# A gated feed-forward layer merged into one stage, with its output stored tile by tile

## What was changed

Stage `gd` is dissolved into `gu`. The high parts of the down weight (`high`) get room that `gu` held as an unused spacer, and the low parts lie over three tiles that are no longer read by then (`normed`, `raw0`, `first`). In the last piece ScalarE casts four down tiles after each of the first three silus; VectorE makes all 12 subtractions ahead of the last piece's first product. TensorE goes straight on from the last up tile to the down product, which takes over the PSUM banks of the transposes. Its first eight `k` run as before over the four token tiles; the last four `k` are done token tile by token tile. Each token tile's addition is followed by a store of its own (256 KB).

```diff
+                def down(part):
+                    act.wait_ge(down_in, 16)
+                    for k in range(KT * part, KT * part + KT):
+                        nc.scalar.copy(high[:, k, :], down_raw[:, k, :]).then_inc(down_hi_n, 1)
...
                         nc.scalar.activation(gate[:, m, :], ps_g[:, i % 2, :], ACT.Silu, scale=UNIT).then_inc(gate_n, 1)
+                        if c == PIECES - 1 and m < GT // KT:
+                            down(m)
...
                 for i in range(GT):
+                    if i == GT - KT:
+                        dve.wait_ge(turned, KT)
+                        dve.wait_ge(first_lo, KT)
+                        for k in range(GT):
+                            dve.wait_ge(down_hi_n, k + 1)
+                            nc.vector.tensor_tensor(low[k // KT][:, k % KT, :], down_raw[:, k, :], f32(high[:, k, :]),
+                                                    ALU.subtract).then_inc(down_lo_n, 1)
...
-                dve.wait_ge(ht_lo, GT)
+                for t in range(KT):
+                    dve.wait_ge(out_full, t + 1)
+                    nc.vector.scalar_tensor_tensor(out=x[:, t, :], in0=ps_o[:, t, :], scalar=UNIT, in1=x[:, t, :],
+                                                   op0=ALU.mult, op1=ALU.add).then_inc(added, 1)
+                dve.wait_ge(added, KT)
...
-            keep["done"] = [(ht_lo, GT)]
-        with ExitStack() as stack:
-            s = Scope(nc, stack, "gd", keep["stages"])
...
+                pe.wait_ge(down_lo_n, GT)
+                for k in range(GT - KT):
+                    pe.wait_ge(ht_lo, k + 1)
+                    for t in range(KT):
+                        outward(k, t)
+                pe.wait_ge(ht_lo, GT)
                 for t in range(KT):
...
+                    for k in range(GT - KT, GT):
+                        ins = outward(k, t)
+                    ins.then_inc(out_full, 1)
...
-                after(sp, done)
-                sp.dma_start(rows(out), keep["x"][:]).then_inc(stored, 16)
-                sp.wait_ge(stored, 16)
+                for t in range(KT):
+                    sp.wait_ge(added, t + 1)
+                    sp.dma_start(rows(out)[:, t, :], keep["x"][:, t, :]).then_inc(stored, 16)
+                sp.wait_ge(stored, 16 * KT)
```

More of the change, by code:

```diff
@@ L2203, in gated_ffn @@
             s = Scope(nc, stack, "gu", keep["stages"])
-            normed = s.sb("normed", [P, KT, D], F32)
+            with ExitStack() as under:
+                normed = Scope(nc, under, "gu", keep["stages"]).sb("normed", [P, KT, D], F32)
+            low = [s.sb("low0", [P, KT, D], F32R)]
             stats = s.sb("st", [P, KT, 6], F32), s.sb("mv", [P, KT, 2], F32), s.sb("root", [P, 3, KT], F32)
@@ L2209, in gated_ffn @@
             w_up = [s.sb(f"w1{i}", [P, KT, PIECE], F32R) for i in range(2)]
-            s.sb("under_probs", [P, UNDER_PROBS], F32)
-            raw = [s.sb(f"raw{i}", [P, KT, PIECE], mybir.dt.int32) for i in range(2)]
+            high = s.sb("high", [P, GT, D], F32R)
+            s.sb("under_probs", [P, UNDER_PROBS - GT * D], F32)
+            with ExitStack() as under:
+                raw = [Scope(nc, under, "gu", keep["stages"]).sb("raw0", [P, KT, PIECE], mybir.dt.int32)]
+            low.append(s.sb("low1", [P, KT, D], F32R))
+            raw.append(s.sb("raw1", [P, KT, PIECE], mybir.dt.int32))
             w = [[s.sb(f"w0{i}", [P, KT, PIECE], F32R) for i in range(2)], w_up]
-            first = s.sb("first", [P, KT, PIECE], F32)
+            with ExitStack() as under:
+                first = Scope(nc, under, "gu", keep["stages"]).sb("first", [P, KT, PIECE], F32)
+            low.append(s.sb("low2", [P, KT, D], F32R))
             ps_t = s.psum("ps_t", [P, KT, 512])
@@ L2217, in gated_ffn @@
             ps_u = s.psum("ps_u", [P, 2, 512])
+            ps_o = ps_t
+            down_hi_n, down_lo_n, out_full, added = s.sem("down_hi_n"), s.sem("down_lo_n"), s.sem("out_full"), s.sem("added")
             w_in, w_hi, w_lo, first_n, first_lo = s.sem("w_in"), s.sem("w_hi"), s.sem("w_lo"), s.sem("first_n"), s.sem("first_lo")
@@ L2343, in _ @@
                                       lambda k: xt[0][:, k, :], lambda k: xt[1][:, k, :]).then_inc(full, 1)
-            keep["done"] = [(ht_lo, GT)]
-        with ExitStack() as stack:
-            s = Scope(nc, stack, "gd", keep["stages"])
[L2348 to L2365, removed]
-                for t in range(KT):
[L2367 to L2385, removed]
@@ new lines, in outward @@
+                def outward(k, t):
+                    tok = slice(P * t, P * t + P)
+                    return split_product(nc.tensor, ps_o[:, t, :], lambda _: ht[0][:, k, tok], lambda _: ht[1][:, k, tok],
+                                         lambda _: high[:, k, :], lambda _: low[k // KT][:, k % KT, :], steps=1,
+                                         start=(k == 0), stop=(k == GT - 1))
+                pe.wait_ge(down_lo_n, GT)
[3 more added lines that the diff above has]
+                        outward(k, t)
@@ L2388, in build @@
+                pe.wait_ge(ht_lo, GT)
+                for t in range(KT):
+                    for k in range(GT - KT, GT):
+                        ins = outward(k, t)
+                    ins.then_inc(out_full, 1)
+            keep["added"] = added
 def build(nc, I, out):
@@ L2432, in build @@
             gated_ffn(nc, I, keep)
-            done, stored = keep["done"], keep["stages"].sem("stored")
+            added, stored = keep["added"], keep["stages"].sem("stored")
             @block.sync
             def _(sp):
-                after(sp, done)
-                sp.dma_start(rows(out), keep["x"][:]).then_inc(stored, 16)
-                sp.wait_ge(stored, 16)
+                for t in range(KT):
+                    sp.wait_ge(added, t + 1)
+                    sp.dma_start(rows(out)[:, t, :], keep["x"][:, t, :]).then_inc(stored, 16)
+                sp.wait_ge(stored, 16 * KT)
 def layouts(a):
```

## What the kernel has to compute

```python
DIM, HIDDEN, SCALE = 512, 1536, 1.0 / 127.0
w_gate = randint((HIDDEN, DIM), -127, 128)     # int32
w_up   = randint((HIDDEN, DIM), -127, 128)
w_down = randint((DIM, HIDDEN), -127, 128)

def gated(x):                                  # x: (512, 512)
    gate = silu(x @ (w_gate * SCALE).T)        # (512, 1536)
    up   = x @ (w_up * SCALE).T
    return (gate * up) @ (w_down * SCALE).T    # (512, 512)

x = x + gated(layernorm(x))
```

## Where the time went without the edit

| what | before |
|---|---|
| median of 3 runs | 1640.17 us (1635.78 to 1644.97) |
| the profiled execution's own time | 1640.03 us |
| its span | 1637.9 us |
| PE / DVE / ACT busy, share of the span | 94% / 80% / 71% |
| last gate and up piece, 1570.43 to 1592.59 us | PE busy 22.11, DVE 7.95, ACT 6.86 us |
| the three products of the layer (gate, up, down) | 144 matmuls each, PE busy 35.9, 33.2 and 34.5 us |
| ScalarE casts of the down weight | 12, mean 619 ns |
| VectorE subtractions of the down weight | 12, mean 685 ns |

### Profiler output for the unedited kernel

One profiled execution on the slowest core, in us unless ns is written; L12 is line 12 of the kernel. 1 busy time (PEld: TensorE's weight loads), 2 busy tenths in 40 slices (PEclk: granted clock), 3 DMA queues, 4 the chain that ended last, 5 costly groups with the idle time before them and its releaser, 6 DMA issues. The chain is left out here.

```text
span 1637.9 us, 24039 instructions
## 1 busy us (share of the span) xinstructions
PE 1536.0 (94%) x8272; PEld 896.8 (55%) x8272; DVE 1305.4 (80%) x3141; ACT 1157.9 (71%) x2188; POOL 259.6 (16%) x274
## 2 busy tenths in 40 slices
PE   7999999999999999999999999998967779889898
PEld 6666666666666644444444444444645455644776
DVE  4777777777777689999999999998878786597442
ACT  4666666666666599999999999994857356577431
POOL 6223322432243500000000000002000220410000
PEclk9999999999999999999999999999988769979899
DMA  7533334343433695655555555625200361542320
GB/s 213 173 130 128 141 117 136 122 148 111 143 115 132 195 204 123 179 122 129 125 127 128 129 129 128 146 65 190 103 18 10 90 157 48 133 114 66 96 92 26
DMA packets 111622, 199.84 MB, mean 122 GB/s; under 512 B 11881, under 2 KB 18057, under 8 KB 110990
## 3 DMA queue, kind: packets, MB, share of 16 engines
q1 hardware_dynamic: 111502, 198.32, 42.9%
HBM read 130.80 MB, written 54.71 MB: 113 GB/s over the span
## 5 line engine op out<-in xcount | busy, mean ns | idle before, releaser
L638 ACT ACTIVATE mix_probs<-l0x_bank 128x512 f32<-128x512 f32 x1024 | 508.6, 626 | 24.5 <-PE l0x_bank L709 24.5
L414 DVE CUSTOM_DVE_ANT_0 cm_above<-l0x_bank,cm_above 128x256 f32<-128x256 f32 x1024 | 372.8, 421 | 115.0 <-ACT cm_above L348 115.0
L670 DVE TENSOR_TENSOR mix_psums<-mix_psums,mix_probs 128x2048 f32<-128x2048 f32 x192 | 440.1, 2292 | 20.5 <-ACT mix_probs L638 0.9
L348 ACT ACTIVATE cm_above<-l0x_bank 128x512 f32<-128x512 f32 x512 | 279.4, 600 | 113.6 <-PE l0x_bank L459 113.5
L709 PE MATMUL l0x_bank<-l0x_qs,mix_ks 98*128 98x512 f32 x1024 | 280.0, 414 | 0.0
L709 PEld LDWEIGHTS l0x_bank<-l0x_qs,mix_ks 98*128 98x128 f32 x1024 | 182.3, 188 | 163.9 <-ACT mix_probs L638 82.6
L734 PE MATMUL l0x_bank<-mix_probs,mix_v 128*32 128x512 f32 x2048 | 245.3, 597 | 0.0
L41 PE MATMUL l0x_bank<-cm_wv,cm_ctx 128*128 128x512 f32 x816 | 223.9, 411 | 0.0
L41 PE MATMUL l0x_bank<-cm_ctx,cm_wk 128*128 128x512 f32 x816 | 223.7, 410 | 0.0
L41 PEld LDWEIGHTS l0x_bank<-cm_ctx,cm_wk 128*128 128x128 f32 x816 | 143.1, 188 | 56.4 <-issue 31.3
L41 PEld LDWEIGHTS l0x_bank<-cm_wv,cm_ctx 128*128 128x128 f32 x816 | 143.3, 188 | 55.9 <-issue 31.2
(11 more groups left out here) (370 smaller groups left out, 1728.5 us busy)
## 6 DMA issues: line engine op xcount, KB each, us to landing
mix_ks<-ctx_keys SPq DMA_DIRECT2D x192, 256.0 KB, 4.4
ctx_keys<-cm_k_cut SPq DMA_DIRECT2D x34, 1024.0 KB, 4.4
cm_ctx_raw<-ctxT SPq DMA_DIRECT2D x34, 512.0 KB, 6.7
ctx_values<-cm_v SPq DMA_DIRECT2D x17, 1024.0 KB, 5.2
mix_v<-ctx_values SPq DMA_DIRECT2D x64, 256.0 KB, 2.7
w_raw<-L_ffn_w SPq DMA_DIRECT2D x8, 1024.0 KB, 9.5
at_ks<-ctx_keys SPq DMA_DIRECT2D x12, 256.0 KB, 9.9
gu_raw<-L_ffn_w_gate SPq DMA_DIRECT2D x3, 1024.0 KB, 5.1
```

The lines of the kernel that those rows point to most:

```text
L348: nc.scalar.activation(above[n % MX_SLOTS][:], bank[:, b:b + 2, HALF:], ACT.Relu).then_inc(max_cut, 1)
L414: nc.vector.tensor_tensor_reduce(out=rest, in0=bank[:, b + j, 0:HALF], in1=rest, scale=1.0, scalar=-FAR, op0=ALU.add, op1=ALU.max, accum_o ...
L638: nc.scalar.activation(probs[n % NPROBS][:, j, t, :], bank[:, i % RING, :], ACT.Exp, scale=SCALE).then_inc(ring_read, 1)
L670: nc.vector.tensor_tensor(total[:], total[:], p[:, :, t, :], ALU.add).then_inc(tile_added, 1)
```

## On the chip

Run time stayed within half a per cent, down by 0.48%.

The changed kernel takes 1634.02 us (median of 20 runs, 1628.62 to 1638.84), the kernel before 1641.86 us (median of 20 runs, 1635.78 to 1649.07). The ratio is 0.9952, with a 95% interval of 0.994 to 0.9963: faster by 0.4 to 0.6%, some 7.8 us. The profiled execution took 1632.53 us with a span of 1630.8 us, 7.1 us less than the span before.

A forecast was written before the change was run, and what follows sets the result against it. TensorE was taken to bound the end of the kernel, pausing only between stages. Pause and slow clock 3.7 + 1.6 = 5.3 us, plus 1.8 for the store, made 7.1: from 1640.2 to 1633 us, 8 in 10 between 1628 and 1638.

The forecast's parts named there:

- The outcome held likeliest: Whole kernel: a time within 0.5% of the kernel before, chance 0.55; faster by over 0.5% 0.42, slower 0.03.
- The pause: Ahead of the down product: TensorE idles 3.71 us while last hidden and first down tiles are split; the change removes it.
- The slow clock behind the pause: Start of the down product: 9 matmuls take 3.70 us at 0.54 clock, 2.1 at full clock; about 1.6 us gained.
- The store: Kernel's end: the last store shrinks from 1 MB, 4.3 us, to 256 KB, about 2.5 us; 1.8 us gained.
- The additions: Behind the down product: no gain, since TensorE is already busy for 2.02 of their 2.74 us.
- The moved splits: Last gate and up piece: 8.2 us of subtractions fit VectorE's 9.48 us idle; 7.4 us of casts delay a silu up to 1.5.
- The slower way: Last gate and up piece: 12 casts hold back the gates, TensorE pauses three times, its clock falling; 5 us more, 1645 us.

## Afterwards

### Why the prediction was right, and which of its terms were mis-sized

The forecast was 1633 us, in a range of 1628 to 1638, by a gain of 7.1 us. 1634.02 us was measured, and the profiled span is 7.1 us shorter. The outcome held likeliest, within half a per cent, is the one that came, and narrowly: the ratio is 0.9952, and its interval, 0.9940 to 0.9963, reaches beyond half a per cent. The mechanism was the one forecast, but two terms of the sum were mis-sized, and by luck their errors of about half a microsecond cancelled.

The main cause: TensorE no longer pauses ahead of the down product. This was worth 4.8 of the 7.1 us: 3.74 us of pause and 1.06 us of a down product that is shorter (34.50 to 33.44 us). It is shown by the run in which only the wait for the last hidden tile was put back: a pause of 2.20 us came back, and with it a stretch of slow clock that made the down product 1.79 us longer; the end came 4.01 us later. The other 2.2 to 2.3 us are the store by token tiles: with one store of 1 MB put back the tail behind the last addition went from 4.13 to 6.34 us, and with the four stores alone in the kernel before it went from 6.40 to 4.17 us.

- **The pause, forecast 3.7 us, measured 3.74 us.** Right. Of it, 2.20 us are the last hidden tile's product and the two steps of its split, the time that the run with that wait put back shows; the remaining 1.5 us are the two steps of the first down tile's split.
- **The slow clock behind the pause, forecast 1.6 us, net 1.06 us.** This is the step that was mis-sized, and not because the clock cost less. With two spacers of 64 and 96 bytes in the changed kernel, which let all operands of the layer's matmuls begin at one offset within 128 bytes of a partition, as those of the down product did before, the down product takes 32.65 us. So 34.50 - 32.65 = 1.85 us had been lost behind the pause, and all of it came back: the granted clock stays at 1.00. From the start of the first matmul to that of the last it was 34.10 us before (1596.30 to 1630.40) and is 32.41 us with the spacers (1587.93 to 1620.34): 1.7 us of the 1.85 are slow clock, close to the forecast. The rest is that without a pause the first matmul of a product begins 0.16 us before the last one of the product ahead ends (1592.37 against 1592.53 us in the changed kernel), and behind a pause it does not. But the change gave 0.79 us away again (33.44 - 32.65), because it put parts of the down weight at other offsets than the hidden tiles, which the forecast did not ask about. That this is the cause is shown by the two spacers, which alone brought 33.44 to 32.65 us, and by a run in which only the high parts of the down weight were moved: the 48 matmuls whose operands thereby came to like offsets went from 0.234 to 0.227 us each, the other 96 stayed at 0.231.
- **The store, forecast 1.8 us, measured 2.2 to 2.3 us.** Mis-sized the other way. The forecast drew a straight line from 64 KB in 2.1 us, which was a load, to the store of 1 MB in 4.3 us, and read 2.5 us for 256 KB. A store of 256 KB landed in 2.0 us, no later than the load of 64 KB. The Trainium skill, "DMA: Bandwidth & Descriptors", section "Anatomy of one DMA — SWDGE (gpsimd) path", gives a fixed part of about 2.0 us and the bytes at 436 GB/s on top, for a transfer issued in another way than here; by it 1 MB is estimated at 4.4 us, which the 4.3 measured here bears out, and 256 KB at 2.6 us, where the measured 2.0 decides.
- **The additions, forecast to give nothing.** Right: TensorE already ran beneath three of them. With the stores by tile in the order of before, the additions 0.69 us apart, the tail was 4.17 us, against 4.13 with the order by token tiles.
- **The moved splits, forecast to fit.** Right: the second silu, the one delayed most, starts 0.34 us later (up to 1.5 was allowed), VectorE keeps 1.87 us of idle time, and TensorE is busy in all of the last piece's 22.12 us.
- **The slower way, 1645 us by gates held back.** It did not come: TensorE has no gap in the last piece and its clock stays at 1.00.

A caution on sizes: single runs of one kernel differ by up to 13 us, and in the seven traces most of the spread lies ahead of this stage. That the two profiled spans differ by just the forecast 7.1 us is partly luck: the medians differ by 7.8 us, and the trace of the kernel before was 1.7 us ahead at the layer's first matmul but lost this again in its first gate piece, at a lower granted clock (13.18 us, against 11.46 in the changed kernel), which the change does not explain: the kernel before with four stores took 11.46 us there. The parts of 0.3 to 4 us are read from stretches of single traces, where the pieces at full clock repeat within 0.02 us (the last up product took 10.92 or 10.93 us in the kernel before and in all variants except the one with the spacers, which shifts that product's tiles too). The slow stretch repeats less well: behind the same pause of 3.74 us the first 135 down matmuls took 32.46 us in the kernel before and 32.27 us in the kernel before with four stores, where the granted clock had begun to fall within the pause (0.93 there, against 1.00).

### What to carry to other kernels

A pause of the matmul engine costs its length and can cost a stretch at the low clock on top: ahead of the down product 2.20 us of pause cost 1.79 us more and 3.74 us cost 1.85 more, while a pause of 2.24 us elsewhere, in the trace of the 2.20 one, was followed by full clock. So move the preparation of the next product's operands into idle time of the other engines, and begin that product with the steps whose operands are ready. A last store is worth cutting so that only a small piece follows the last result (6.4 to 4.1 us here); the order of the last product need not change for it. After tiles are moved, compare the time of one matmul at full clock before and after, since a new placement can take back part of a gain.

### What the runs showed of the hardware

The fall of the clock does not come in proportion to the pause: after 2.20 us the granted clock was 0.50 in the window that lies wholly in the slow stretch, after 3.71 us it was 0.54 over a window that reaches a little beyond it; 1.79 and 1.85 us were lost. Nor does the length of a pause alone decide whether the clock falls: of two pauses in one trace, 2.20 us ahead of the down product and 2.24 us ahead of the attention's output product, only the first was followed by a fall, though TensorE was busy without a gap ahead of both (10.92 and 9.67 us in the windows that end at them). The 0.50 is the lower of the two levels, 1.2 GHz against 2.4. The Trainium skill, "TensorE: Matmul & The Clock Gate", section "What's actually happening", names two states of the array's clock, half and full, set by how busy the engine has been; the 0.50 and the 1.00 here agree with it.

The pace of float32r matmuls of 128x512, each with its own weight load, depended on where the operands begin within 128 bytes of a partition. The table gives the offsets in bytes past a multiple of 128, from the placement of the tiles, and the time per matmul at full clock, worked out as the length of the product divided by its matmuls, or from the starts of single matmuls in the trace:

| product | weights loaded | streamed operand | us |
|---|---|---|---|
| up, changed kernel | 96 | 96 | 10.92 / 48 = 0.228 |
| gate, changed kernel | 0 | 96 | 11.20 / 48 = 0.233 |
| down, changed kernel, first 48 | 32 | 96 (high), 32 (low) | 0.234 |
| down, changed kernel, other 96 | 32 | 96 (high), 0 (low) | 0.231 |
| down, high parts first, first 48 | 32 | 32 | 0.227 |
| down, high parts first, other 96 | 32 | 32 (high), 0 (low) | 0.231 |
| down, kernel before, 13th to last | 32 | 32 | (1630.40 - 1600.70) / 131 = 0.227 |
| all three, two spacers | 32 | 32 | 0.227 |

Like offsets ran at 0.227 to 0.228 us, unlike ones at 0.231 to 0.234. Unlike loaded and streamed operands are enough for it: the gate product streams from 96 alone and loads from 0 alone. What in the chip makes the difference, whether 128 bytes is its period, and whether two unlike streamed operands would slow it by themselves, stays open; no run here separated these.
